# Spreading the 72 pre-converted weight chunks over all 32 experts

**Profiler page.** How to read it: one execution, slowest core, us unless ns; L and a number is a source line. 1 busy time by engine, 2 the same in 40 slices (tenths; PEclk the granted TensorE clock), 3 DMA queues, 4 the chain that set the end, 5 groups by cost and what they waited for, 6 DMA issues and landing times.

```text
span 3108.7 us, 69185 instructions; the slowest of 8 cores (3044.2 to 3108.7 us)
## 1 busy us (share of the span) xinstructions
PE 2459.5 (79%) x28492; PEld 1730.1 (56%) x28620; DVE 1407.9 (45%) x2802; ACT 1223.5 (39%) x2851; POOL 933.5 (30%) x1134
## 2 busy tenths in 40 slices
PE   4667889998897887887887888777887787797836
PEld 2344455455544665765666666555665675576512
DVE  4575554444443544544544444444444444444411
ACT  4424445454545433433433443343343343443300
POOL 1222222232222333423433333333333433332200
PEclk9889999999997898988888899887888797898968
DMA  9896989999999799899899899799799899989998
GB/s 233 165 123 73 130 111 119 127 122 125 119 122 201 145 176 205 196 176 192 202 185 177 219 172 192 195 180 181 203 187 182 201 193 180 227 178 181 213 330 296
DMA packets 155316, 554.54 MB, mean 178 GB/s; under 512 B 65024, under 2 KB 73600, under 8 KB 118656
## 3 DMA queue, kind: packets, MB, share of 16 engines
q0 software_dynamic: 136848, 470.15, 85.8%
q1 hardware_dynamic: 18160, 79.97, 8.1%
HBM read 927.48 MB, written 226.49 MB: 371 GB/s over the span
## 4 chain that ended last, share of the span: by engine, by line
PE 30%; DMA 26%; issue 22%; POOL 9%; ACT 5%; DVE 5%; another core or an unknown queue 1%; DVEq 1%; SPq 0%; POOLq 0%; ACTq 0%
DMA ring<-wd 20%; PE PQ L595 18%; PE PQ L575 6%; POOL std L366 5%; DMA yk_sb<-y_rows 3%; ACT xg L711 3%; DMA x_sb<-x 2%; PE PQ L466 2%; DVE y_sb L984 2%; ACT y_sb L730 2%; PE PQ L560 2%; POOL y_rows L349 1%; DVE xg L968 1%; PE PQ L635 1%
## 5 line engine op out<-in xcount | busy, mean ns | idle before, releaser
L595 PE MATMUL PQ<-ring,h_sb 128*128 128x0 bf16 (+1 forms) x6144 | 688.1, 251 | 305.7 <-DMA ring<-wd 164.0
L575 PE MATMUL PQ<-xg,ring 128*128 128x0 bf16 x12288 | 739.5, 225 | 16.8 <-issue 10.3
L575 PEld LDWEIGHTS PQ<-xg,ring 128*128 128x128 bf16 x12288 | 730.9, 101 | 21.6 <-issue 20.5
L595 PEld LDWEIGHTS PQ<-ring,h_sb 128*128 128x128 bf16 x6144 | 329.6, 102 | 578.6 <-issue 308.6
L466 PE MATMUL PQ<-wkv,xnT 128*128 128x512 bf16 x2048 | 492.2, 396 | 38.9 <-issue 27.5
L730 ACT ACTIVATE y_sb<-PQ,wsl_sb 128x1024 bf16<-128x1024 f32 x256 | 285.7, 1117 | 522.9 <-PE PQ L595 436.5
L968 DVE CAST xg<-PQ 128x1024 bf16<-128x1024 f32 x256 | 309.3, 1219 | 383.6 <-PE PQ L560 274.6
L973 DVE TENSOR_TENSOR h_sb<-ga_sb,PQ 128x512 bf16<-128x512 bf16 x384 | 263.7, 688 | 454.7 <-ACT ga_sb L720 443.3
L720 ACT ACTIVATE ga_sb<-PQ 128x512 bf16<-128x512 f32 x384 | 228.9, 597 | 514.8 <-PE PQ L575 455.7
L984 DVE TENSOR_SCALAR y_sb<-PQ,wsl_sb 128x1024 bf16<-128x1024 f32 x256 | 325.1, 1281 | 227.1 <-PE PQ L595 158.8
L349 POOL DMA_INDIRECT y_rows<-y_sb,ids_sb x256 | 256.4, 1001 | 472.1 <-DVE y_sb L984 307.2
(11 more groups left out here) (129 smaller groups left out, 1611.8 us busy)
## 6 DMA issues: line engine op xcount, KB each, us to landing
ring<-guw POOLq DMA_DIRECT2D x144, 1024.0 KB
ring<-wbf POOLq DMA_DIRECT2D x72, 1024.0 KB, 6.7
ring<-wd POOLq DMA_DIRECT2D x72, 1024.0 KB, 14.3
wbf<-guw POOLq DMA_DIRECT2D x48, 1024.0 KB, 33.2
yk_sb<-y_rows SPq DMA_DIRECT2D x8, 4096.0 KB, 20.8
x_sb<-x SPq DMA_DIRECT2D x24, 1024.0 KB, 16.3
wbf<-wd POOLq DMA_DIRECT2D x24, 1024.0 KB, 31.9
wkv<-wkv POOLq DMA_DIRECT2D x16, 1024.0 KB, 24.4
```

The source lines that it names most:

```text
L575: last = e.matmul(pair[:, b * 512:(b + 1) * 512].shape_from_register(shape_g), lhsT=ring[ic][:, icc * 256 + b * 128:icc * 256 + (b + 1) * ...
L595: last = e.matmul(dst, lhsT=h_sb[:, ic, r, :], rhs=rw, start=(ic == 0), stop=(ic == NICC - 1))
```

**Old kernel.**

| | us |
|---|---|
| time, median of 3 (lowest to highest) | 3108.49 (3106.95 to 3190.94) |
| the profiled execution, its time | 3110.54 |
| its span, slowest core (4) | 3108.7 |
| spans of the eight cores | 3044.2 to 3108.7 |

**Task.**

```python
xn = _layernorm(x, axis=-1)                       # x: (4, 2048, 2048) fp32
x = x + attn(xn, wq, wk, wv, tau, nu) + ffn(xn, gate_w, w_gate, w_up, w_down)
# attn: 16 heads, q, k, v l2-normalised, causal softmax
# ffn: 32 experts, top 8 of each token, inner size 768
g = jax.nn.silu(jnp.einsum('th,ehi->eti', xt, w_gate))
u = jnp.einsum('th,ehi->eti', xt, w_up)
y = jnp.einsum('eti,eih->eth', g * u, w_down)
out = jnp.einsum('eth,te->th', y, full_w)
```

**Modification.** The same number of chunks is converted, at the same places of the first stage and in the same eight groups of nine, but other ones: chunks 7 and 8 of every expert, and chunk 6 of experts 0, 4, ..., 28. Everything else is loaded as fp32. Group c, and with it its semaphore, now belongs to experts 4c to 4c+3.

```diff
 NCV = 8
-CV_STEP = 4
+CV_CHUNKS = [[(6, 4 * c)] + [(m, 4 * c + i) for i in range(4) for m in (7, 8)] for c in range(NCV)]
+CV_NO = {(ee, m): (c, k) for c, l in enumerate(CV_CHUNKS) for k, (m, ee) in enumerate(l)}
 CV_AT = {4 + 5 * j // 2: j for j in range(NCV * 9)}
...
         def convert_chunk(e, j):
-            c, m = j // RG, j % RG
-            dst = wbf_d[c, m]
+            c, k = j // 9, j % 9
+            m, ee = CV_CHUNKS[c][k]
+            dst = wbf_d[c, k]
             if m >= NICC:
                 dst = dst.rearrange("p (a c) -> p a c", c=C)
-            e.dma_start(out=dst, in_=chunk_of(CV_STEP * c, m)).then_inc(S[f"cv{c}"], 16)
+            e.dma_start(out=dst, in_=chunk_of(ee, m)).then_inc(S[f"cv{c}"], 16)
 
         def load_ring(e, ee, m):
             dst = ring[m][:]
-            if ee % CV_STEP == 0 and ee < CV_STEP * NCV:
-                if m == 0:
-                    e.wait_ge(S[f"cv{ee // CV_STEP}"], 16 * RG)
-                src = wbf_d[ee // CV_STEP, m]
+            if (ee, m) in CV_NO:
+                c, k = CV_NO[(ee, m)]
+                e.wait_ge(S[f"cv{c}"], 16 * 9)
+                src = wbf_d[c, k]
             else:
                 src = chunk_of(ee, m)
                 if m >= NICC:
```

**Outcome.** New time over old: 0.9608, so faster.

| | before | after |
|---|---|---|
| runs compared, us | 3106.95, 3108.49 | 2983.26, 2988.54 |
| ratio, 95% interval | 1 | 0.9608 [0.9567, 0.9649] |
| the profiled execution: its time, its span | 3110.54, 3108.7 | 2988.54, 2986.7 |
| spans of the eight cores | 3044.2 to 3108.7 | 2948.6 to 2986.7 |

The kernel is about 122 us faster (3.9%). The slowest core was core 4 before and is core 1 after.

A forecast was written before the change was run, and what follows sets the result against it. Weight transfers bind the expert stage, with DMA the steady bound after the change: 3108 us less 93 (31 steps of 3.0 saved) plus 3 for the start gives 3018 us, 8 in 10 between 2972 and 3068.

The forecast's parts named there:

- The bound: Expert stage: weight transfers hold the kernel; after the change DMA stays the bound, 57.3 us a step above the PE's 53.
- Where the loss was: Expert stage: down matmuls idle 164.0 us in 24 waits for fp32 weights; converted experts leave the DMA engines idle.
- the shorter request: Expert stage: every expert's request for down weights becomes shorter by two or three times 3.1 us.
- The sum: Expert stage: 245 us per four experts less 16 idle, plus 1 us a step, gives 58.3; 31 steps save 93 us.
- The 16 us: Expert stage: DMA queue idle time once in four experts, read from 94.6% busy in 300 us, to be filled.
- The allowance of 1 us: Expert stage: added to each step for the gaps that remain, making 57.3 us into 58.3.
- the floor of 57.3 us: Expert stage: time of a step without the idle time, 229 us for four experts.
- the 3 us that the prediction added: Start of the expert stage: the first expert loads its gate/up weights as fp32, costing a few us, 3 in the sum.
- The other side: Expert stage: queue idle time stays, down chunks land 26 us after request, 1 us a step won, 3075 us; no separate chance.
- The conversions: Attention stage: the conversions move the same bytes; no time was added for them.

**Why the prediction was right.**

The main cause of the measured outcome is that the one queue that feeds the weights no longer runs dry while the experts are computed. From 1200 to 2600 us the DMA engines had a busy share of 94.8% before and 101.9% after, mean of the cores, with the same bytes in all; a step (from one expert's gate/up matmuls to the next one's, 31 in all) fell from 60.7 to 57.2 us, and its product with the busy share, the queue's work in a step, hardly moved: 57.6 and 58.3 us. Over 31 steps that is 111 of the 117 us that the mean core gained; the other 6 us came at the end, behind the last expert's gate/up matmuls, where the last down matmul starts 20.3 us after the last gate/up one on core 4, and 28.1 before. The clock is not the cause: on core 4 the gate/up and down matmuls together were busy 1428 us before and 1423 after.

The share counts overlapping packets twice and so reads 102% when the queue is full. Adding up instead, from the start and the duration of every packet in the traces, the part of the 16 engines that had none under way gives 4.7 us of idle time in a step before and 0.5 after, mean of the cores. Those 4.2 us are more than the 3.5 us gained, since the work in a step rose by 0.6 us.

**The bound.** The prediction said that the queue of weight transfers binds the expert stage, before and after. It does: with every load made bf16, so that the queue was busy 63%, a step took 53.6 us, 3.6 us less than in the changed kernel.

**Where the loss was.** It said that a heavy expert, whose weights all come as fp32, makes the down matmuls wait (164.0 us in 24 waits on core 4), while a light one, all bf16, leaves the DMA engines idle for about 16 us once in four experts, and that the change fills this. It did fill it; the waits fell only to 97.1 us in 23 and are not what the gain is made of.

But two things were needed, and the runs price them. With the same number of bf16 loads in each expert, but at gate/up chunks in place of the down chunks, and all else as in the changed kernel, the time was 0.979 of the kernel before on the same chip and the step 58.8 us: spreading alone gives 1.9 us of the 3.5. The other 1.6 us come from the loads being down chunks. That the placement brings them is measured, across two chips; how it does is in part argued. All three down chunks are asked for only when the last down matmuls are done. As fp32 they alone keep the queue busy for about 19 us (three at 6.3 us), they landed 20 to 25 us after the request, and the down matmuls until the next request took 31 to 36 us more. This loop, 55 to 61 us in the steps looked at on core 4, is as long as the queue's own 57 us, and so the queue runs out of work in some steps: idle time by the packets was 2.2 us a step in this kernel (2.9 on cores 0 to 3, 1.4 on cores 4 to 7) against 0.5 in the changed one. On core 4 more than half of the 1.2 us by which its step was longer is not idle time, and what it is was not found. With two or all of the three down chunks as bf16 they need 10 to 13 us of the queue. The prediction named the shorter request but took its sum from the queue's bytes alone. That sum holds only because the change also shortens the loop; the same sum for the even gate/up loads would have given the same 57.3 us, and they took 58.8.

**The sum.** It was: four experts take 245 us, less 16 us of idle time, 57.3 us a step; 1 us added for gaps that remain, 58.3; 31 steps of 3.0 us saved are 93 us. Core 4 took 57.3 us a step, so it saved 4.0 in each and 124.7 in all. The term that was too small is the idle time. The 16 us were read from a busy share of 94.6% as if a full queue read 100%; the four slices of that stretch which are not 9 (6, 0, 0 and 6 tenths of 7.5 us) hold 18 to 21 us of idle time, 20.1 by the packets. With 20 us the floor is 56.3 us. The allowance of 1 us was then about right in size: 0.5 us of idle time remained in a step on core 4, and the queue's work rose by 0.5. That the floor of 57.3 us is just what was measured is two differences that cancel, and luck.

Two more pieces were not in the sum. Core 4 gained 8 us behind the last gate/up matmul, and 138 us in all. The kernel gained 122, because the slowest core is now core 1, which gained 85: its steps fell from 60.6 to 57.7 us, but its first gate/up matmul started at 1025.2 instead of 1006.6 us. Why it started later was not tried; in the mean of the cores the start is 1012 us before and after, and so the 3 us that the prediction added for the first expert's fp32 gate/up weights didn't show either.

**The other side.** The danger named was that gathers and scatters behind a larger backlog keep the down chunks landing after 26 us, so that the queue's idle time stays. They do land after 24 to 26 us on core 4, against 26 to 29 before, so the landing hardly fell; but this is now a full queue at work and no longer a loss, and the step still fell. The landing time was the wrong sign to watch; the busy share was the right one.

**The conversions.** It said that they move the same bytes and so change nothing in the attention stage. With the bf16 loads where they were before (all nine chunks of every fourth expert), and only the conversions new, the slowest of cores 0 to 3 took 3121.6 us, and in the kernel before 3119.6 to 3128.9 on the same chip. For these chunks that holds in the time. As a rule it doesn't: with gate/up chunks 0 and 1 of every expert (and 2 of every fourth) converted and loaded as bf16, the same bytes again, the expert stage began some 73 us later on cores 0 to 3 than in the changed kernel, and the kernel was at 0.9972 of the time before.

The Trainium skill, page "DMA: Bandwidth & Descriptors", section "Specifications", gives about 358 GB/s as the limit of HBM for each core. For what a load reads the traces agree nearly: fp32 chunks cast to bf16 are written at 165 to 170 GB/s, so read at 330 to 340, and the bf16 chunks reach 308 to 364 GB/s in slices of 7.5 us. Reads and writes added are above it: the page of the changed kernel counts 386 GB/s over the whole span. The price of a load is that of the bytes that it reads: about 6.3 us for a fp32 chunk and 3.2 for a bf16 one.

**What to carry to other kernels.**

When transfers of two prices share one queue and the buffers are only one step deep, look at the queue's busy share over time, not at the mean: an idle slice in a transfer-bound stage can't be won back, and the same cheap loads spread evenly fill it. Read the idle time from the empty slices, or against the share that a full queue shows (102% here), and not against 100%: that alone was 4 of 20 us here. Then put the cheap ones where the request comes late and the need comes soon, since the loop from the request over the landing and the work back to the next request is a second limit beside the bytes. The time of a step times the busy share, nearly constant over all placements of the same bytes here (57.0 to 58.4 us), tells at once whether a variant moves work or only idle time, to about 1 us.

**What the runs showed of the hardware.**

A 512 KB store of small rows on SyncE's queue can be held up for longer or shorter by which transfers run on GpSimd's queue, at about the same bytes. Between 400 and 700 us on core 0, GpSimd's queue moved 35.56 MB in 8061 packets (4.4 KB each in the mean) when down chunks were converted, and the store landed after 46.3 us (median of three); with gate/up chunks it moved 34.15 MB in 2392 packets (14.3 KB each), and the store took 136.4 us. The kernel before, with two thirds gate/up chunks, took 93.0 us in the same stretch, still without a stall of the attention stage on that core. Over the whole stage with gate/up chunks the eight stores took between 16.9 and 169.5 us, median 69.6: it is the slow ones that stall. Once the store took longer than its double buffer allows, VectorE stood still for 81.0 us. That the packet size is what does it was not isolated; the address pattern of the chunks differs as well.

The Trainium skill, page "DMA: Bandwidth & Descriptors", section "Queues, rings and completion order", states that each DMA engine goes round the queues that have work and drains a whole packet of one before it turns to the next. By that, larger pieces in the other queue mean a longer wait for each small one; the traces agree in direction (46.3 to 136.4 us), and no run here tests it alone, nor shows that a packet of the profile is a packet in this sense.

One thing stays open. On cores 0 and 1 the PE waited only 15 us in all for down weights in the changed kernel, on cores 4 to 7 97 to 115 us, at the same step of about 57 us. On core 1 other engines show waits of up to 6.3 us that the trace puts down to another core or an unknown queue. On cores 4 to 7 VectorE and ScalarE show none of these after the change, but did before it (up to 6.8 us), while cores 0 and 1 had none then; and there too the cores with such waits were those that waited less for weights (132 to 164 us against 217 to 224). Which work fills that difference was not tried.
